# Experts' first layer as three fp32r passes, inputs turned inside the attention loop, one pass of 16 rows for the second bias

## The diff under test

- The hidden layer's inputs and scaled weights are kept as high and low fp32r halves; each hidden product becomes three fp32r matmuls in place of one float32 matmul.
- The weights are split in unit 7: ScalarE rounds them at the end of its unit, VectorE subtracts before it makes the low keys of unit 8.
- The second normalisation writes in place. The four sequences are turned in units 22, 24, 26 and 28, into the bank that the next queries use, between the second set of scores and the product with V; ScalarE and VectorE empty the bank there.
- The first three hidden products move from behind unit 31 into it, to where the transposes stood.
- The second bias is kept as 16 rows (high over low), and the chosen mask is doubled to 16 rows, so that one matmul of 16 rows replaces two of 8.

```diff
+        TURNING = {ROOT_STEP + 3 + 2 * b: b for b in range(B)}
-        hbank = [sbank[0][0], sbank[0][1], bx]
+        hbank = [bx, sbank[0][0], sbank[0][1]]
@@ ScalarE
+                elif u in TURNING:
+                    high_xhatT(TURNING[u])
...
+            def high_xhatT(b):
+                act.wait_ge(p_xhatT, b + 1)
+                nc.scalar.activation(xhatT[:, b * T:(b + 1) * T], bx[:], ACT.Copy).then_inc(a_xhatT, 1)
             def late(u):
+                if u == ROUND - 1:
+                    act.wait_ge(g_w1, 1)
+                    nc.scalar.activation(w1_parts[:, 0, :], w1s.rearrange("p e h -> p (e h)"), ACT.Copy).then_inc(a_w1, 1)
...
-                if u == UNITS - 1:
-                    high_xhatT(0)
...
-            high_xhatT(3)
@@ VectorE
-                nc.vector.tensor_tensor(pick[:], pick[:], best[:, 1, :].unsqueeze(2).to_broadcast([P, NT, E]),
+                nc.vector.tensor_tensor(picks[:], pick[:].unsqueeze(2).to_broadcast([P, NT, 2, E]),
+                                        best[:, 1, :].unsqueeze(2).unsqueeze(3).to_broadcast([P, NT, 2, E]),
                                         ALU.is_ge).then_inc(v_pick, 1)
...
+                if u in TURNING:
+                    low_xhatT(TURNING[u])
+            def low_xhatT(b):
+                c = slice(b * T, (b + 1) * T)
+                dve.wait_ge(a_xhatT, b + 1)
+                nc.vector.tensor_tensor(xhatL[:, c], bx[:], xhatT[:, c].bitcast(F32), ALU.subtract).then_inc(v_xhatL, 1)
             def aside(u):
+                if u == ROUND - 1:
+                    dve.wait_ge(a_w1, 1)
+                    nc.vector.tensor_tensor(w1_parts[:, 1, :], w1s.rearrange("p e h -> p (e h)"),
+                                            w1_parts[:, 0, :].bitcast(F32), ALU.subtract).then_inc(v_w1, 1)
...
-                    last = normal(1, xhat, xn, range(2 * n, 2 * n + 2))
-                    if n == NT // 2 - 1:
+                    last = normal(1, xn, xn, range(2 * n, 2 * n + 2))
+                    if n % 2 == 1:
                         last.then_inc(v_xhat, 1)
@@ TensorE
+                if u in TURNING:                       # in between(u)
+                    turn_xhat(TURNING[u])
...
                 if u == UNITS - 1:                     # in step(u), after turns 0 and 1
-                    turn_xhat(0)
+                    pe.wait_ge(v_w1, 1)
+                    pe.wait_ge(v_xhatL, B)
+                    hidden(0)
...
                     pe.wait_ge(a_e, 6 * UNITS - 2)
-                    turn_xhat(1)
-                    turn_xhat(2)
+                    hidden(1)
+                    hidden(2)
...
+                if u in TURNING:                       # in queries_next, before project_q
+                    pe.wait_ge(v_xhatL, TURNING[u] + 1)
                 project_q(kn)
...
+            def hidden(n):
+                b, g = n // G, n % G
+                if n >= 3:
+                    pe.wait_ge(a_hid, n - 2)
+                c = slice(b * T, (b + 1) * T)
+                wh, wl = (w1_parts[:, m, g * P:(g + 1) * P] for m in range(2))
+                mm(hbank[n % 3][:], wh, xhatT[:, c], start=True, stop=False)
+                mm(hbank[n % 3][:], wl, xhatT[:, c], start=False, stop=False)
+                mm(hbank[n % 3][:], wh, xhatL[:, c], start=False, stop=True).then_inc(p_hid, 1)
...
-            turn_xhat(3)                               # behind unit 31
-            hidden(0)                                  # between turns 1 and 2 of unit 31's probabilities
-            hidden(1)                                  # behind turn 4
-            hidden(2)                                  # behind choice(1)
...
                 if r == PAIRS:                         # in output_block
-                    for part in b2_parts:
-                        mm(dst, part, maskT[:, b * T:(b + 1) * T], start=False, stop=False)
+                    mm(dst, b2_parts[1], maskT[:, b * T:(b + 1) * T], start=False, stop=False)
```

More of the change, by code:

```diff
@@ L70, in attention_and_experts @@
         w_later = sb("w_later", [P, PAIRS - 2, 6, P], F32R)
-        xhat = sb("xhat", [P, NT, C])
-        xhatT = sb("xhatT", [P, TOK])
-        w1s = sb("w1s", [P, E, HID])
+        xhatT = sb("xhatT", [P, TOK], F32R)
+        xhatL = sb("xhatL", [P, TOK], F32R)
+        w1s = yT[:, 2, HD + 2 * E * HID:HD + 3 * E * HID].rearrange("p (e h) -> p e h", e=E)
+        w1_parts = sb("w1_parts", [P, 2, E * HID], F32R)
         w2_sb = sb("w2_sb", [P, G, C])
-        b2_sb = sb("b2_sb", [E, C])
+        b2_sb = sb("b2_sb", [2 * E, C])
+        below = sb("below", [2 * E, 1])
         rows8 = sb("rows8", [E, 3, C])
@@ L89, in attention_and_experts @@
         pick = sb("pick", [P, NT, E])
+        picks = sb("picks", [P, NT, 2, E])
         best = sb("best", [P, 2, NT])
@@ L98, in attention_and_experts @@
         rden = [sb(f"rden{i}", [P, 8]) for i in range(2)]
-        mask_t = sb("mask_t", [E, TOK], F32R)
+        mask_t = sb("mask_t", [2 * E, TOK], F32R)
         scratch = sb("scratch", [P, 512])
@@ L108, in attention_and_experts @@
         maskT = mask_t[:]
-        b2_parts = (xh[0:E, PAIRS * C:(PAIRS + 1) * C], xh[0:E, (PAIRS + 1) * C:(PAIRS + 2) * C])
+        b2_parts = (xh[0:2 * E, PAIRS * C:(PAIRS + 1) * C], xh[0:2 * E, (PAIRS + 1) * C:(PAIRS + 2) * C])
         wout_parts = (xh[:, 0:PAIRS * C], w_qk[:].rearrange("p q w c -> p (q w c)"))
@@ L157, in attention_and_experts @@
         s_y, v_n = sem("s_y"), sem("v_n")
-        p_xhatT, a_xhatT = sem("p_xhatT"), sem("a_xhatT")
+        p_xhatT, a_xhatT, v_xhatL = sem("p_xhatT"), sem("a_xhatT"), sem("v_xhatL")
+        a_w1, v_w1 = sem("a_w1"), sem("v_w1")
         p_maskT, v_maskT = sem("p_maskT"), sem("v_maskT")
@@ L208, in queries @@
             return src, high, low
-        hbank = [sbank[0][0], sbank[0][1], bx]
+        hbank = [bx, sbank[0][0], sbank[0][1]]
         ebank = [sbank[1][0], sbank[1][1]]
         obank = pt
-        tb = hbank + ebank
-        TURNED = (2, 0, 1, 3)
         kbank = [ebank[1], ebank[0]]
@@ L243, in _ @@
             sp.dma_start(w2_sb[:], w2.rearrange("(g e) h c -> (e h) g c", g=G)).then_inc(d_late, 16)
-            sp.dma_start(b2_sb[:], b2).then_inc(d_late, 16)
+            for h in range(2):
+                sp.dma_start(b2_sb[h * E:(h + 1) * E, :], b2).then_inc(d_late, 16)
             for r in range(1, ROUNDS):
@@ L294, in _ @@
             nc.gpsimd.memset(ones[:], 1.0)
+            ordered(nc.gpsimd.memset(below[:], -1.0))
+            nc.gpsimd.affine_select(out=below[:], in_=below[:], compare_op=ALU.is_ge, fill=0.0, base=-E,
+                                    pattern=[[0, 1]], channel_multiplier=1)
             for e in range(E):
@@ L319, in scaled_weights @@
                 pool.wait_ge(v_cols, 1)
-                for dst, a in ((w1s[:], 1), (w1b, 2)):
+                for dst, a in ((w1s, 1), (w1b, 2)):
                     nc.gpsimd.tensor_tensor(dst, w1_sb,
@@ L434, in split_high @@
                 nc.scalar.activation(RING[n % len(RING)][0], source(n), ACT.Copy).then_inc(a_hi, 1)
[L436 to L439, removed]
+            def high_xhatT(b):
+                act.wait_ge(p_xhatT, b + 1)
+                nc.scalar.activation(xhatT[:, b * T:(b + 1) * T], bx[:], ACT.Copy).then_inc(a_xhatT, 1)
             def late(u):
+                if u == ROUND - 1:
+                    act.wait_ge(g_w1, 1)
+                    nc.scalar.activation(w1_parts[:, 0, :], w1s.rearrange("p e h -> p (e h)"), ACT.Copy).then_inc(a_w1, 1)
                 if u in (UNITS - 4, UNITS - 3):
-                    act.wait_ge(d_late, 16 * 3)
+                    act.wait_ge(d_late, 16 * 4)
                     act.wait_ge(s_k, UNITS - 4)
@@ L454, in late @@
                 if u == UNITS - 1:
-                    for n in (1, 2):
-                        high_xhatT(n)
                     act.wait_ge(s_k, UNITS)
@@ L736, in _ @@
             nc.vector.tensor_tensor(w2_parts[1], w2_sb[:], w2_parts[0].bitcast(F32), ALU.subtract)
-            nc.vector.tensor_tensor(b2_parts[1], b2_sb[:], b2_parts[0].bitcast(F32), ALU.subtract).then_inc(v_w, 1)
+            nc.vector.scalar_tensor_tensor(out=b2_parts[1], in0=b2_parts[0].bitcast(F32), scalar=below[:, 0:1],
+                                           in1=b2_sb[:], op0=ALU.mult, op1=ALU.add).then_inc(v_w, 1)
             for n in range(2):
@@ L742, in _ @@
                 dve.wait_ge(p_maskT, b + 1)
-                nc.vector.tensor_copy(maskT[:, b * T:(b + 1) * T], kbank[b % 2][0:E, :]).then_inc(v_maskT, 1)
+                nc.vector.tensor_copy(maskT[:, b * T:(b + 1) * T], kbank[b % 2][0:2 * E, :]).then_inc(v_maskT, 1)
             for n in range(2, 4):
@@ L950, in queries_next, with turn_xhat @@
                     pe.wait_ge(v_logit, u - LOGITS[0] + 1)
+                if u in TURNING:
+                    pe.wait_ge(v_xhatL, TURNING[u] + 1)
                 project_q(kn)
[L953 to L956, removed]
+            def hidden(n):
```

(18 more changed lines are left out.)

## The program it belongs to

```python
xn = layernorm(x)
latent = xn @ w_kv_down; k, v = split(latent @ w_kv_up); q = xn @ w_q
att = softmax(causal(q @ k.T / 8)); attn = (att @ v) @ w_out      # 16 heads of 64
top1 = argmax(xn @ Wg.T); xhat = layernorm(xn)
h   = gelu((xhat * s_e + b_e) @ W1[e] + b1[e])                     # e = 0..7, 32 hidden each
ffn = sum over e of (top1 == e) * (h @ W2[e] + b2[e])
out = x + attn + ffn
```

## Where the time went without the edit

| | |
|---|---|
| median of 3 runs | 387.56 us (387.43 to 388.04) |
| the profiled execution's own time | 387.45 us |
| its span | 385.5 us |
| busy: TensorE (PE) | 362.5 us (94%) |
| busy: VectorE (DVE) | 314.8 us (82%) |
| busy: GpSimd (POOL) | 300.9 us (78%) |
| busy: ScalarE (ACT) | 265.6 us (69%) |
| chain that ended last | PE 60%, ACT 24%, DVE 12%, issue 1%, DMA 1% |
| granted TensorE clock | 0.991 |

### One profiled run, no edit

One profiled execution on the slowest core, in us unless ns is written; L12 is line 12 of the kernel. 1 busy time (PEld: TensorE's weight loads), 2 busy tenths in 40 slices (PEclk: granted clock), 3 DMA queues, 4 the chain that ended last, 5 costly groups with the idle time before them and its releaser, 6 DMA issues.

```text
span 385.5 us, 7578 instructions
## 1 busy us (share of the span) xinstructions
PE 362.5 (94%) x2580; PEld 269.3 (70%) x2580; DVE 314.8 (82%) x1054; ACT 265.6 (69%) x790; POOL 300.9 (78%) x300
## 2 busy tenths in 40 slices
PE   3668999999999999999999999999999999999996
PEld 2456777777777777777777777777777777645674
DVE  4757888878888888898899999999889889675984
ACT  2357777757777777777777777777777788636881
POOL 2399998877888888899998899999999899501441
PEclk9889999999999999999999999999999999999999
DMA  8100000001000000010000000300000000300001
GB/s 241 68 2 2 0 2 1 2 29 55 3 2 0 2 1 3 29 54 2 2 3 2 0 3 27 111 1 3 2 0 2 1 3 10 101 2 0 27 27 55
DMA packets 11497, 8.42 MB, mean 22 GB/s; under 512 B 1570, under 2 KB 10308, under 8 KB 11460
## 3 DMA queue, kind: packets, MB, share of 16 engines
q1 hardware_dynamic: 10884, 7.49, 6.2%
q10 hardware_dynamic: 576, 0.46, 0.4%
HBM read 4.54 MB, written 1.05 MB: 14 GB/s over the span
## 4 chain that ended last, share of the span: by engine, by line
PE 60%; ACT 24%; DVE 12%; issue 1%; DMA 1%; ACTq 0%; DVEq 0%
PE s L858 19%; PE by L875 19%; ACT PR L406 8%; PE bx L831 7%; DVE KL L609 6%; ACT QH L387 5%; ACT KH L391 4%; ACT VS L397 4%; ACT PT L415 3%; PE pt L1030 2%; PE pt L1036 2%; PE pt L1031 2%; PE s L991 1%; DMA yT<-in_L_attn_w_kv_up_dram 1%; DVE PT L637 1%
## 5 line engine op out<-in xcount | busy, mean ns | idle before, releaser
L314 POOL TENSOR_SCALAR PR<-PR,rden 128x512 f32<-128x512 f32 (+3 forms) x256 | 273.5, 1089 | 32.2 <-DVE rden L631 32.2
L406 ACT ACTIVATE PR<-s,mn 128x512 f32<-128x512 f32 (+3 forms) x256 | 132.0, 527 | 59.9 <-DVE mn L619 59.9
L619 DVE CUSTOM_DVE_ANT_0 s<-s,pos_qk 128x512 f32<-128x512 f32 (+3 forms) x256 | 117.4, 518 | 2.8 <-PE s L858 2.6
L875 PE MATMUL by<-PT,VS 128*64 128x256 f32 (+3 forms) x512 | 76.0, 439 | 0.3 <-issue 0.3
L866 PE MATMUL pt<-ident,PR 128*128 128x128 f32 x512 | 66.5, 273 | 0.3 <-DVE PT L637 0.3
L866 PEld LDWEIGHTS pt<-ident,PR 128*128 128x128 f32 x512 | 59.5, 140 | 9.6 <-issue 0.8
L875 PEld LDWEIGHTS by<-PT,VS 128*64 128x64 f32 x512 | 34.1, 136 | 37.4 <-issue 31.2
L858 PE MATMUL s<-KH,QH 64*128 64x512 f32 (+3 forms) x256 | 47.2, 365 | 9.3 <-DVE KL L609 6.7
L406 ACT ACTIVATION_READ_ACCUMULATOR PR<-s,mn 128x1 f32 x256 | 52.4, 205 | 0.0
L415 ACT ACTIVATE PT<-pt 128x512 f32<-128x512 f32 (+2 forms) x96 | 40.4, 456 | 9.7 <-PE pt L866 9.7
L637 DVE COPY PT<-pt 128x512 f32<-128x512 f32 (+2 forms) x96 | 45.5, 502 | 1.3 <-PE pt L866 1.3
(11 more groups left out here) (182 smaller groups left out, 548.7 us busy)
## 6 DMA issues: line engine op xcount, KB each, us to landing
w_qk<-w_later SPq DMA_DIRECT2D x6, 256.0 KB, 2.3
yT<-in_L_attn_x_dram SPq DMA_DIRECT2D x4, 256.0 KB, 4.9
PR<-in_L_attn_x_dram SPq DMA_DIRECT2D x4, 256.0 KB, 3.8
yT<-in_L_attn_w_kv_up_dram SPq DMA_DIRECT2D x2, 384.0 KB, 5.3
w_v<-w_later SPq DMA_DIRECT2D x3, 256.0 KB, 2.5
out_dram<-VS SPq DMA_DIRECT2D x3, 256.0 KB, 2.2
w_later<-in_L_attn_w_out_dram SPq DMA_DIRECT2D x1, 512.0 KB
yT<-in_L_attn_w_q_dram SPq DMA_DIRECT2D x1, 384.0 KB, 5.9
```

Of the source, the lines that this page charges most:

```text
L314: last = nc.gpsimd.tensor_scalar(rows, rows, rden[i][:, col:col + 1], None, ALU.mult)
L406: last = nc.scalar.activation(PR[i][h][:, ROWS[j]:ROWS[j] + w], src[:, c0:c0 + w], ACT.Exp, scale=-1.0, bias=mn[i][:, col:col + 1], accum_ ...
L619: last = nc.vector.tensor_tensor_reduce(out=src[:, c0:c0 + w], in0=src[:, c0:c0 + w], in1=pos_qk[:, 512 - w:512], scale=1.0, scalar=3.0e38 ...
L875: last = mm(by[h * DH:(h + 1) * DH, j * P:T], VS[s][:, j, i * P + h * DH:i * P + (h + 1) * DH], PT[h][:, j, j * P:T], start=j == 0, stop=j ...
```

## Expected

Bound by a slackless closed loop in the units (scores, product with V, queries, ScalarE's halves, low keys) and mostly TensorE in the end stage. Terms -3.5 + 2.0 + 1.6 = +0.1 us gave 387.7 us, range 386.2 to 389.4.

## On the chip

Change in run time: +1.0%.

The changed kernel takes 391.09 us (median of 6 executions, 389.8 to 393.87) where the kernel before takes 387.5 us in the same comparison (387.16 to 388.04): a ratio of 1.0101, with a 95% interval of 1.0066 to 1.0136; times 387.5 us that is 3.9 us slower (2.6 to 5.3). The six executions also spread over 4.1 us, where the six of the kernel before spread over 0.9 us and 29 later ones over 2.7 us, and their granted TensorE clock lies between 0.981 and 0.996.

What follows compares the result with a forecast made beforehand.

Steps and rivals of the forecast that it cites:

- about +1.6 us, once: Unit 7: a transposition, copy, rounding and subtraction come between high and low keys, adding about 1.6 us once.
- Four turnings at about 0.5 us each: Units 22 to 28: four turnings enter TensorE's sequence between scores and the product with V, +2.0 us in all.
- End stage -3.5 us: End stage: about -3.8 us from hidden products and bias matmuls, counted as -3.5 because VectorE's splits may keep some.
- the three passes: Expert loop: three fp32r passes take about 0.69 us against 0.86 per hidden product; five products save 0.8 us.
- The second bias as one matmul of 16 rows: End stage: one bias matmul of about 0.43 us replaces a pair of 0.67, saving 0.9 us over four sequences.
- The 0.3 us ahead of the last turn of unit 31's probabilities: Unit 31: one turning and one hidden product leave, bringing only about 0.3 us because GpSimd delivers the last probabilities late.
- The slower side that was named: Units 22 to 28: emptying the bank delays minima and next queries about 0.5 us per unit, 389.7 us; slower had chance 0.32.

## Looking back

### Why the prediction was wrong

**The forecast** was 387.7 us, no measurable change: -3.5 us in the end stage, +2.0 us for four turnings of the experts' inputs, +1.6 us for splitting the scaled weights in unit 7. Measured were 391.09 us.

**The main cause.** The scaled weights are split in unit 7 by a rounding on ScalarE and a subtraction on VectorE, and the subtraction stands ahead of the low keys that TensorE's next scores need. It makes TensorE idle for 1.9 us, which costs 1.8 us once, and behind that idle time TensorE's clock can fall to half, which cost 3.2 us more where a trace shows it. With only the subtraction moved one unit later the changed kernel took 387.57 us, as the kernel before (ratio 1.0003, 0.9990 to 1.0016), against 391.09 us. With nothing but the split added, the kernel before went from 387.5 to 392.27 us (ratio 1.0119); with TensorE's idle time filled by matmuls whose result is thrown away, it came back to 389.54 us (1.0060), while the wait itself stayed as long.

**The step that failed: "about +1.6 us, once" for unit 7.** The path was seen (a transposition, a copy, a rounding and a subtraction between high and low keys), and the wait was nearly right in size: the step from one unit's low keys to the next, here into unit 8, went from 9.84 to 11.66 us. But a wait of TensorE was priced as its length alone. With the split alone the granted clock read 0.50 (1.2 GHz) for about 7 us behind the wait, and the unit after it took 13.06 us in place of 9.84. So the term should have been 1.8 us plus up to 3.2 us. In the changed kernel's own profile the clock did not fall there (the step into unit 9 is 9.86 us); its six executions had granted clocks of 0.981 to 0.996, 0.986 on average, where every kernel without the wait, or with it filled, averaged 0.993 or 0.994. That fits a fall in some executions and not in others, and so does the gain of 3.5 us, 1.7 us more than the wait, when the subtraction is moved. It is not shown: the only traced execution has no fall, and the mean clock of an execution does not tell by itself, because the start lowers it too (the trace with the fall reads 0.991, and so does that of the kernel before, whose slow stretches lie in its first 35 us). Of the spread of 4.1 us, 2.9 us lie within the spans; the slowest execution also spent 3.3 us outside its span, where the other five spent 2.1 us.

The Trainium skill, page "TensorE: Matmul & The Clock Gate", section "What's actually happening", says that a monitor sets the clock by how busy TensorE has been recently, and that what it observes is "free-running" and not aligned to the kernel's start. This case's traces agree as far as they go: idle times of 1.88 us (the changed kernel) and 1.87 us (the kernel before with the split alone) in the same place were followed by no fall in the first trace and by a fall in the second.

**Four turnings at about 0.5 us each.** Right in kind: with the hidden layer left in float32, so without VectorE's subtraction of the inputs, each still cost 0.59 us, and the chain shows TensorE's transposes alone. Units 22, 24 and 26 lost 0.58 us each. Unit 28 lost 0.94 us: there the choice of the expert lies on VectorE ahead of the low keys, and its last step, doubled to 16 rows, took 0.57 us in place of 0.30. The prediction left that out. The term was 2.0 us and measured 2.7 us.

**End stage -3.5 us.** Nearly right: the time from the last low keys to the end of the span went from 68.2 to 64.9 us, -3.3 us. Of it the three passes are worth 0.8 us (64.9 against 65.7 us with the float32 hidden layer), as predicted. The second bias as one matmul of 16 rows was put at 0.9 us; with that alone the end stage shrank by 0.6 us and the time by no measurable amount (387.28 us). The 0.3 us ahead of the last turn of unit 31's probabilities did not come: that turn follows GpSimd's last divisions, which took 10.09 us in place of 9.67 us, and it started 15.1 us behind the last low keys (338.42 - 323.30), where it had started 15.2 us behind them (332.45 - 317.27). Why the divisions took longer is open; they took 9.99 us with the float32 hidden layer too.

**The slower side that was named**, a bank that is emptied too late and holds up units 22 to 28 (389.7 us, which the stated range up to 389.4 us did not even hold), did not happen. Without the weights' split the terms are +2.7 and -3.3 us, together -0.6 us. The spans of the kernel with the subtraction moved show most of it, a median of 385.25 us against 385.7 us for the kernel before. Its time does not, 387.57 against 387.52 us in the same comparison.

What stays open: after its last recorded instruction and before its first, the changed kernel spends 2.1 to 3.3 us outside the span, with the subtraction moved as well, and the kernel before 1.8 to 2.0 us. No run here explains these 0.1 to 1.5 us. The main cause does not rest on them: with the subtraction moved the median span falls by 3.75 us, from 389.0 us, and the median time by 3.5 us.

### What to carry to other kernels

Price a wait of TensorE in a dense stretch twice: its length, and what the following matmuls cost at half clock if the level falls; a profile in which it did not fall is no proof that it never does (the changed kernel's profile had a mean clock of 0.996, its other five executions 0.981 to 0.990). Before a small instruction goes into an engine's order, look whether what it waits for comes later than what its successor waits for: the same subtraction cost 3.5 us ahead of the low keys and nothing in a wait of its engine one unit later. And a gain at the end bought with work inside a closed loop must be compared with the loop's price per unit: here 3.3 us at the end were paid for with 2.7 us in four units.

### What the runs showed of the hardware

Behind an idle time of 1.87 us in otherwise continuous work the granted clock fell from 2.4 to 1.2 GHz; it fell about 0.6 us after TensorE was busy again, and stayed low for some 7 us of continuous work. Behind an idle time of 1.88 us in the same place another trace shows no fall. With eight useless matmuls of 1.86 us in that idle time the level stayed in the trace, and the kernel was 2.3 us faster.

The start of the program also differs between the traces: the low keys of unit 3 came at 45.7 to 48.0 us in the eight traces, and score passes of 512 columns, both heads together, took a step of 0.43 us in some stretches before it and 0.23 us in others. In the changed kernel's trace such slow steps stand at 17.75 us too, where the granted clock reads 1.00, so the durations and the clock's record disagree there.
